# Threshold search split between VectorE and ScalarE: sums of signs in place of matmul folds

### Which function is being tuned?

```python
x_norm = xn / jnp.maximum(jnp.linalg.norm(xn, axis=-1, keepdims=True), 1e-12)
mean_sim = jnp.einsum('nbl,mbl->nm', x_norm, x_norm) / B
k = max(int(N * 0.3), 1)                       # N = 512
_, idx = jax.lax.top_k(mean_sim, k + 1)
...                                            # mask: the first k that are not the node itself
A = jnp.where(mask, mean_sim, 0)
deg = A.sum(axis=0)
dinv = jnp.where(deg > 0, jax.lax.rsqrt(deg), 0)
An = dinv[:, None] * A * dinv[None, :]
xw = jnp.einsum('nbl,lo->nbo', xn, weight)
out = jnp.einsum('sd,sbl->dbl', An, xw) + bias
```

### What was edited?

The folds go. In each round VectorE counts chunks 0 and 1 and ScalarE counts chunks 2 and 3, by an activation with Sign whose accumulator sums +1 and -1 over the row; candidates carry a half, so that no key equals one. VectorE settles the bits of chunks 0 and 1 from its counts and those of 2 and 3 from the sums of signs. The rest of ScalarE's work in that stretch is cut into pieces by `prepare(i)`, one behind the counts of each round; the conversion of the low halves moves there too. The scale of W_O moves into the copy out of its transpose. TensorE does the weight products without folds between them; some banks change.

```diff
-        DEG, MAXES, SPREAD = SB[:, 0:NC], SB[:, P:3 * P], GL
-        XW_FIRST = (WB, YB, TB, VB)
+        DEG, MAXES, SPREAD = GG[:, 0:NC], GG[:, P:3 * P], GL
+        XW_FIRST = (WB, YB, TB, SB)
...
-            def scale_weight(w):
+            def scale_weight(w, chunks):
                 act.wait_ge(wq_ok, 3)
-                sc.activation(raw[w][:], raw[w][:], ACT.Copy, scale=w_mul[:, w:w + 1]).then_inc(w_scaled, 1)
-
-            scale_weight(0)
+                for c in chunks:
+                    sc.activation(raw[w][:, c, :], raw[w][:, c, :], ACT.Copy, scale=w_mul[:, w:w + 1]).then_inc(w_scaled, 1)
+
+            scale_weight(0, range(NC))
...
-            for c in range(NC):
+
+            def low_half(c):
                 sc.activation(offset[:, c, :], low_halves[:, c, :, 0], ACT.Copy,
                               scale=1.0 / (1 << LOW_BITS)).then_inc(low_ready, 1)
...
+                sc.activation(wo_t[:, c, :], TB[:], ACT.Copy, scale=w_mul[:, 3:4]).then_inc(wot_out, 1)
...
-            for w in range(1, 4):
-                scale_weight(w)
-            high_parts(0)
-            turned_wo(0)
-            low_parts(0)
-            for c in range(1, NC):
-                turned_wo(c)
+            def prepare(i):
+
+                if i < 3:
+                    scale_weight(1, (i,))
+                elif i < 5:
+                    high_parts(0, (0, 1) if i == 3 else (2, 3))
+                elif i == 5:
+                    scale_weight(1, (3,))
+                elif i < 8:
+                    low_parts(0, (0, 1) if i == 6 else (2, 3))
+                elif i < 12:
+                    turned_wo(i - 8)
+                elif i < 14:
+                    low_half(2 * i - 24)
+                    low_half(2 * i - 23)
+                elif i < 18:
+                    scale_weight(2, (i - 14,))
+                elif i < 20:
+                    high_parts(1, (0, 1) if i == 18 else (2, 3))
+                elif i < 22:
+                    low_parts(1, (0, 1) if i == 20 else (2, 3))
+                elif i < 24:
+                    evacuate_first_xw(i - 22)
+                elif i == 24:
+                    make_h(2, 2, 0, (NG // 2 + 1) * 16)
+                elif i == 26:
+                    make_h(3, 3, 0, (NG // 2 + 1) * 16)
+                elif i == 28:
+                    evacuate_first_xw(2)
+                elif i == 29:
+                    evacuate_first_xw(3)
+
+            def count_signs(keys, cd, i):
+
+                act.wait_ge(tested, i + 1)
+                for c in (2, 3):
+                    sc.activation(compared[:, c, :], keys[:, c, :], ACT.Sign, bias=cd[:, c:c + 1], scale=-1.0,
+                                  accum_out=signs[:, c:c + 1]).then_inc(counted, 1)
+
+            for i in range(HIGH_BITS):
+                count_signs(key_high, cand[0], i)
+                prepare(i)
             for c in range(NC):
                 act.wait_ge(offset_ready, c + 1)
                 sc.activation(offset[:, c, :], offset[:, c, :], ACT.Relu,
                               scale=float(1 << LOW_BITS)).then_inc(offset_pos, 1)
-            make_h(2, 2, 0, (NG // 2 + 1) * 16)
-            evacuate_first_xw(0)
-            make_h(3, 3, 0, (NG // 2 + 1) * 16)
-            evacuate_first_xw(1)
-            evacuate_first_xw(2)
-            high_parts(1)
-            low_parts(1)
-            high_parts(2)
-            low_parts(2)
-            evacuate_first_xw(3)
+            for i in range(HIGH_BITS, HIGH_BITS + LOW_BITS):
+                count_signs(key_low, cand[1], i)
+                prepare(i)
+            high_parts(2, range(NC))
+            low_parts(2, range(NC))
...
-                ve.memset(base[part], 0.0).then_inc(sim_done, 1)
+                ve.memset(base[part], -0.5).then_inc(sim_done, 1)
...
-                    for c in range(NC - 1):
-                        ve.tensor_scalar(compared[:, c, :], keys[:, c, :], b[:, c:c + 1], g[:, c:c + 1], ALU.subtract,
-                                         ALU.is_ge).then_inc(masked, 1)
-                    if i:
-                        ve.tensor_tensor(cd, b, g, ALU.add).then_inc(search, 1)
-                    else:
-                        ve.memset(cd, bit).then_inc(search, 1)
-                    dve.wait_ge(search, n + 1)
-                    c = NC - 1
-                    ve.tensor_scalar(compared[:, c, :], keys[:, c, :], cd[:, c:c + 1], None, ALU.is_ge, ALU.add,
-                                     accum_out=count[:, c:c + 1]).then_inc(search, 1)
+                    ve.tensor_tensor(cd, b, g, ALU.add).then_inc(tested, 1)
+                    dve.wait_ge(tested, rounds + i + 1)
+                    for c in range(2):
+                        ve.tensor_scalar(compared[:, c, :], keys[:, c, :], cd[:, c:c + 1], None, ALU.is_ge, ALU.add,
+                                         accum_out=count[:, c:c + 1]).then_inc(search, 1)
                     ve.tensor_scalar(b, cd, bit - float(int(bit) // 2), None, ALU.subtract).then_inc(search, 1)
-                    dve.wait_ge(folded, rounds + i + 1)
-                    ve.tensor_reduce(count[:, 0:c], SB[:, 0:c * P].rearrange("p (c m) -> p c m", c=c), X,
-                                     ALU.add).then_inc(search, 1)
-                    dve.wait_ge(search, n + 4)
-                    ve.tensor_scalar(g, count, KEEP - 0.5, bit, ALU.is_ge, ALU.mult).then_inc(search, 1)
+                    dve.wait_ge(search, n + 2)
+                    ve.tensor_scalar(g[:, 0:2], count[:, 0:2], KEEP - 0.5, bit, ALU.is_ge, ALU.mult).then_inc(search, 1)
+                    dve.wait_ge(counted, 2 * (rounds + i + 1))
+                    ve.tensor_scalar(g[:, 2:4], signs[:, 2:4], float(N - 2 * KEEP + 1), bit, ALU.is_le,
+                                     ALU.mult).then_inc(search, 1)
                     dve.wait_ge(search, n + 5)
...
-            def fold(i):
-
-                for c in range(NC - 1):
-                    pe.wait_ge(masked, (NC - 1) * i + c + 1)
-                    for p in range(NC):
-                        last = mm(SB[:, c * P:(c + 1) * P], ident_b[:], compared[:, c, p * P:(p + 1) * P], start=(p == 0),
-                                  stop=(p == NC - 1))
-                last.then_inc(folded, 1)
...
-            for piece in range(4):
+            for piece in range(11):
                 gram_of_weights(0, piece)
-            for i in range(HIGH_BITS + LOW_BITS):
-                fold(i)
-                if i < 7:
-                    gram_of_weights(0, 4 + i)
-                elif i == 7:
-                    turn_wo(0)
-                elif i == 8:
-                    take_high_parts(0)
-                elif i < 12:
-                    turn_wo(i - 8)
-                elif i < 23:
-                    gram_of_weights(1, i - 12)
-                    if i == 13:
-                        pe.wait_ge(adj_step, 9)
-                        product_xw(0, 0)
-                    if i == 15:
-                        product_xw(1, 1)
-                    if i == 18:
-                        product_xw(2, 2)
-                elif i == 24:
-                    take_high_parts(1)
-                elif i > 25:
-                    product_wvo((i - 26) // 2, (i - 26) % 2 * 2)
-                    product_wvo((i - 26) // 2, (i - 26) % 2 * 2 + 1)
+            pe.wait_ge(adj_step, 9)
+            product_xw(0, 0)
+
+            pe.wait_ge(sim_done, 3)
+            product_xw(1, 1)
+            turn_wo(0)
+            take_high_parts(0)
+            for k in range(1, NC):
+                turn_wo(k)
+            for piece in range(11):
+                gram_of_weights(1, piece)
+            take_high_parts(1)
+            pe.wait_ge(wot_out, NC)
+            product_xw(2, 2)
+            for n in range(8):
+                product_wvo(n // NC, n % NC)
+            product_xw(3, 3)
             for n in range(8, NC * NC):
                 product_wvo(n // NC, n % NC)
             take_high_parts(2)
             pe.wait_ge(w_lo, 3 * NC)
-            product_xw(3, 3)
```

More of the change, by code:

```diff
@@ L202, in adj_layers @@
         count = carve("small", NC)
+        signs = carve("small", NC)
         count_above = carve("small", NC)
@@ L244, in adj_layers @@
         upper, mirror_mm, sim_done, search, topk = map(sem, ("upper", "mirror_mm", "sim_done", "search", "topk"))
-        masked, folded = sem("masked"), sem("folded")
+        tested, counted = sem("tested"), sem("counted")
         picked, minus_ok = sem("picked"), sem("minus_ok")
@@ L569, in _, with part_of @@
             act.wait_ge(keys_ready, 1)
-            for c in range(NC):
+            def low_half(c):
                 sc.activation(offset[:, c, :], low_halves[:, c, :, 0], ACT.Copy,
                               scale=1.0 / (1 << LOW_BITS)).then_inc(low_ready, 1)
-            def parts_of(w, dst, done, value):
-                for c in range(NC):
+            def part_of(w, dst, done, value, chunks):
+                for c in chunks:
```

(34 more changed lines are left out.)

### Where does the old version spend its time?

One profiled execution on the slowest core, in us unless ns is written; L12 is line 12 of the kernel. 1 busy time (PEld: TensorE's weight loads), 2 busy tenths in 40 slices (PEclk: granted clock), 3 DMA queues, 4 the chain that ended last, 5 costly groups with the idle time before them and its releaser, 6 DMA issues.

```text
span 1109.8 us, 19906 instructions
## 1 busy us (share of the span) xinstructions
PE 1014.9 (91%) x7368; PEld 588.4 (53%) x7388; DVE 797.9 (72%) x1733; ACT 559.3 (50%) x919; POOL 229.7 (21%) x239
## 2 busy tenths in 40 slices
PE   3898998667779999999999999999999999999994
PEld 1454555444535555655555555555555555565552
DVE  7878866999864567667676676767677676767756
ACT  7686775321145454555555454455545455554521
POOL 2554555000311211111121111111111111111100
PEclk9999999989789999999999999999999999999996
DMA  7333720000000002021120202112020210201002
GB/s 260 112 94 108 266 77 1 1 1 1 0 1 2 1 1 77 1 77 39 39 77 1 77 1 77 42 36 77 1 77 1 76 44 34 77 1 39 13 27 76
DMA packets 27908, 55.87 MB, mean 50 GB/s; under 512 B 1061, under 2 KB 1189, under 8 KB 27813
## 3 DMA queue, kind: packets, MB, share of 16 engines
q1 hardware_dynamic: 27812, 54.60, 14.4%
HBM read 37.81 MB, written 16.78 MB: 49 GB/s over the span
## 4 chain that ended last, share of the span: by engine, by line
PE 55%; issue 10%; POOL 2%; DVE 2%; ACT 2%; ACTq 0%; POOLq 0%
PE bank L1242 17%; PE bank L1243 17%; PE bank L1244 17%; PE bank L1492 2%; PE bank L1440 2%; POOL arena L403 1%; ACT arena L686 1%; POOL arena L427 1%; DVE xr L1207 0%; DVE arena L1089 0%; DVE arena L1110 0%; ACT arena L692 0%; ACT arena L545 0%; DVE arena L1185 0%; DVE arena L1161 0%
## 5 line engine op out<-in xcount | busy, mean ns | idle before, releaser
L1242 PE MATMUL bank<-arena 128*128 128x128 f16 (+2 forms) x832 | 195.1, 258 | 6.3 <-DVE arena L1089 3.5
L1243 PE MATMUL bank<-arena 128*128 128x128 f16 (+2 forms) x832 | 194.9, 258 | 0.0
L403 POOL TENSOR_TENSOR arena<-arena 128x512 f16<-128x512 f32 x64 | 79.4, 1241 | 554.4 <-ACT arena L545 491.0
L1244 PE MATMUL bank<-arena 128*128 128x128 f16 (+2 forms) x832 | 190.9, 258 | 0.0
L1089 DVE SCALAR_TENSOR_TENSOR arena<-bank,arena 128x512 f16<-128x512 f32 x128 | 87.9, 686 | 60.6 <-ACT arena L692 60.6
L692 ACT ACTIVATE arena<-bank 128x512 f16<-128x512 f32 x128 | 76.2, 596 | 103.1 <-PE bank L1244 103.0
L679 ACT ACTIVATE arena<-bank,bias_col,undo 128x512 f32<-128x512 f32 x64 | 49.7, 777 | 148.3 <-PE bank L1244 148.3
L1242 PEld LDWEIGHTS bank<-arena 128*128 128x128 f16 x832 | 81.7, 98 | 49.8 <-issue 10.7
L1243 PEld LDWEIGHTS bank<-arena 128*128 128x128 f16 x832 | 81.8, 98 | 35.7 <-issue 1.3
L1242 PE MATMUL bank<-wvo_hi,arena 128*128 128x512 f16 x256 | 97.5, 381 | 0.0
L1243 PE MATMUL bank<-wvo_lo,arena 128*128 128x512 f16 x256 | 97.5, 381 | 0.0
(11 more groups left out here) (259 smaller groups left out, 2244.4 us busy)
## 6 DMA issues: line engine op xcount, KB each, us to landing
xr<-in_x SPq DMA_DIRECT2D x31, 1024.0 KB, 5.4
out_x<-xr SPq DMA_DIRECT2D x15, 1024.0 KB, 4.3
xr<-in_x SPq DMA_DIRECT2D x2, 512.0 KB, 4.2
raw<-in_L_gnn_W_lang SPq DMA_DIRECT2D x1, 1024.0 KB, 7.8
raw<-in_L_gnn_W_grav SPq DMA_DIRECT2D x1, 1024.0 KB, 10.2
raw<-in_L_gnn_W_V SPq DMA_DIRECT2D x1, 1024.0 KB, 13.9
raw<-in_L_gnn_W_O SPq DMA_DIRECT2D x1, 1024.0 KB, 15.5
out_x<-xr SPq DMA_DIRECT2D x4, 256.0 KB, 2.1
```

Source lines behind the costliest of these rows:

```text
L403: gp.tensor_tensor(h_lo[j % 2], hf[j % 2], h_hi[j % 2], ALU.subtract).then_inc(hlo_ok, 1)
L1242: mm(out_, lh, rh, start=start, stop=False, **kw)
L1243: mm(out_, lh, rl_, start=False, stop=False, **kw)
L1244: return mm(out_, ll, rh, start=False, stop=stop, **kw)
```

### What were the times without the change?

| | |
|---|---|
| time, median of 3 | 1113.17 us (1111.75 to 1114.04) |
| profiled execution | 1111.95 us, span 1109.8 us |
| busy share of the span | TensorE 91%, VectorE 72%, ScalarE 50%, GpSimd 21% |
| 193 to 235 us (first search): busy | VectorE 40.43 of 42 us, TensorE 26.94, ScalarE 14.51 |
| 240 to 283 us (second search): busy | VectorE 41.37 of 43 us, TensorE 33.42, ScalarE 4.94 |
| granted TensorE clock in those two | 0.92, 0.96 |

### What happened to the run time?

Faster: a run takes 1.8% less time than it did.

The kernel takes 1093.34 us (1092.80 to 1093.49) against 1112.82 us for the kernel before beside it, a ratio of 0.9824 [0.9807, 0.9841]: 19.5 us faster, where about 11.5 us had been forecast and the stated range ended at 1096.5 us. The profiled span is 1091.0 us for 1109.8.

What follows compares the result with a forecast made beforehand. VectorE's serial search rounds were taken as the bound: about 19.5 us saved, less 6 to 7 for pieces, about 0.7 for low halves and 1 for the clock, net about 11.5 us faster: 1101.5 us, between 1096.5 and 1107.5.

Steps and rivals of the forecast that it cites:

- VectorE's rounds set this stage: Graph stage: VectorE's serial rounds set the time, busy 40.43 of 42 us in the first search; a round lasts 2.70 us.
- the folds had been hidden behind the count: Search rounds: the removed folds on TensorE hid behind VectorE's count; no saving of their own was stated.
- two sign counts: ScalarE in each search round: two counts take about 1.5 to 1.7 us and end about with VectorE's.
- converting the low halves late: In front of the second search: the low halves give back about 0.7 us.
- the bare round: VectorE's new search round: about 2.05 us instead of 2.70, saving 0.65 us each, about 19.5 us in thirty.
- The two counts: VectorE in each new search round: two counts take about 1.45 us of the 2.05 us.
- the pieces on ScalarE: Work behind ScalarE's counts: pieces exceeding a gap of about half a microsecond add 6 to 7 us over thirty rounds.
- the charge for the clock: TensorE's weight products before the degrees: they may run at the lower clock; 1 us was charged.
- saving before its charges: Both searches: 0.65 us saved in each of thirty rounds, about 19.5 us, before anything given back.

### Why was the prediction right in its mechanism and short in its size?

**What made the kernel faster.** The threshold search is thirty rounds in series, and a round was as long as VectorE's own instructions: three mask tests, one count, the reduction of the folds, the verdict, 2.70 us. Handing two chunks to ScalarE replaces tests and reduction by one more count of 0.67 us and a second verdict, and a bare round, one in which ScalarE is not late, becomes 1.95 us. The two searches fell from 82.0 to 63.1 us, which is 18.9 us; with the 0.7 us given back between them, 18.2 of the 19.5 us of gain stand there. It is the share of ScalarE that pays, not the end of the folds: with the folds gone and all four counts on VectorE the kernel took 1125.25 us, 1.2% slower than before; with three on VectorE and one on ScalarE 1108.32 us; with two and two, the change, 1093.34 us; with one and three 1114.61 us, with VectorE waiting 43.9 us for ScalarE.

**Right.** The prediction held that VectorE's rounds set this stage, that the folds had been hidden behind the count, that two sign counts would take 1.5 to 1.7 us and end about with VectorE's two counts (1.52 us from 227.71 us on), that the pieces of weight preparation placed behind ScalarE's counts would lengthen some rounds, and that converting the low halves late would cost about 0.7 us before the second search (0.7 measured: 5.04 us for 4.32).

**Mis-sized: the bare round.** This is the largest term of the miss. The round was put at 2.05 us from recorded durations, a saving of 0.65 us a round. The two counts had been put at 1.45 us; in the trace they take 1.34, since VectorE starts the second 0.67 us after the first, though a count is recorded with 0.74. A candidate follows the last by 1.95 us where ScalarE is not late (227.51 to 229.46 us in the timeline). 0.10 us in thirty rounds is 3.0 us of gain not forecast. The trace of the kernel before had shown it: there too the instruction behind a count of 0.75 us starts 0.67 us after it (196.96 to 197.63 us).

**Mis-sized: the pieces on ScalarE.** The pieces of weight preparation behind ScalarE's counts were charged 6 to 7 us; thirty rounds of 1.95 us would be 58.5 us, the searches took 63.1, so the excess is 4.6 us. Each piece costs what its step exceeds ScalarE's gap by, which is 0.53 us from the end of its two counts to the next candidate. In the timeline of ScalarE after, the first half of a set of high parts steps by 202.03 - 201.09 = 0.94 us:

```profile
201.09 0.25 ACT L586 ACTIVATE tl_hi<-bank 128x128 f16<-128x128 f32 x1
...
202.03 0.73 ACT L644 ACTIVATE arena<-arena 128x512 bf16<-128x512 int16 x1
```

VectorE's verdict on the signs waits for it in that round, and the next candidate comes after 2.37 us:

```profile
201.42 0.17 DVE L986 TENSOR_TENSOR arena<-arena 128x4 f32<-128x4 f32 x1
...
203.59 0.17 DVE L995 TENSOR_SCALAR arena<-arena 128x2 f32<-128x2 f32 x1 [0.34 <-ACT arena L644]
203.79 0.16 DVE L986 TENSOR_TENSOR arena<-arena 128x4 f32<-128x4 f32 x1
```

The longest piece, the rows of a tile, steps by 251.13 - 249.77 = 1.36 us:

```profile
249.77 0.80 ACT L546 ACTIVATE arena<-xr,nmr_h,rstd_h 128x512 f32<-128x512 f32 x1
...
251.13 0.72 ACT L644 ACTIVATE arena<-arena 128x512 bf16<-128x512 uint16 x1
```

and VectorE's round there is 2.78 us:

```profile
250.10 0.16 DVE L986 TENSOR_TENSOR arena<-arena 128x4 f32<-128x4 f32 x1
...
251.64 0.89 DVE L991 TENSOR_SCALAR arena<-arena 128x4 f32<-128x4 f32 x1
...
252.67 0.17 DVE L995 TENSOR_SCALAR arena<-arena 128x2 f32<-128x2 f32 x1
252.88 0.16 DVE L986 TENSOR_TENSOR arena<-arena 128x4 f32<-128x4 f32 x1
```

The last verdict starts at 252.67 us, 0.03 behind the end of ScalarE's second accumulator read (252.45 + 0.19), so ScalarE ends this round. The list of waits does not name it, because VectorE was held by something else meanwhile: the small subtraction at L991 is recorded with 0.89 us where it otherwise has 0.17, and ends 0.03 us after an operation on GpSimd does (251.35 + 1.15). In the kernel before, in which ScalarE counts nothing, the same kind of subtraction is stretched in the same way. Why the two engines meet is not shown, only that they do. First GpSimd in the kernel after, then GpSimd and VectorE in the kernel before:

```profile
251.35 1.15 POOL L404 TENSOR_TENSOR arena<-arena 128x512 f16<-128x512 f32 x1 [58.33 <-ACT arena L550]
```

```profile
242.46 1.15 POOL L403 TENSOR_TENSOR arena<-arena 128x512 f16<-128x512 f32 x1 [5.04 <-ACT arena L549]
242.70 0.94 DVE L965 TENSOR_SCALAR arena<-arena 128x4 f32<-128x4 f32 x1
```

By itself that stretch would have cost about 0.7 us of the 0.83 (an estimate: the first verdict starts 0.80 us behind the subtraction's start, where it is 0.12 elsewhere), so the two causes lie over each other here. The piece alone is enough: with one chunk on VectorE and three on ScalarE, where no subtraction is stretched, the same two rounds last 3.48 us for 2.66, which is 0.82 more.

Two such rounds at 0.83 us over the bare round, four of the former kind at 0.42, one with two low halves at 0.50 and eight weight scalings at 0.07 make 4.4 of the 4.6 us; the second halves, which the prediction charged too, lay free in the gap. With scaling, parts and rows of tiles cut to one column the selection started 3.8 us earlier, where these rows give 2 x 0.83 + 4 x 0.42 + 8 x 0.07 = 3.9; the two stretched subtractions were gone there as well, since GpSimd's operations fell on counts.

**Wrong: the charge for the clock.** One microsecond was charged because weight products on TensorE at its lower clock might bring the degrees later behind the last bit. The net is nothing: from the last bit to the end of the degrees it took 19.80 us for 19.78. But the clock did slow the products, and the degrees do wait for them. TensorE had been idle for 12.1 us before its last stretch of work ahead of the degrees, which begins at 252.65 us; it was granted 0.50 there until about 257, and the first sixteen weight products took 8.54 us (253.88 to 262.42), where the next sixteen, at 1.00, took 7.08. What the prediction missed is on the other side of the sum. In the kernel before the degrees waited for the products as well, and with three chunks on VectorE and one on ScalarE, where the products are early, the degrees end 19.13 us behind the last bit, against 19.74 before and 19.76 after: both kernels pay about 0.6 us, an estimate from these three. And the change moved twelve small matmuls, 1.25 us in the kernel before, from between the products and the degrees to ahead of the products, which makes up for products that end 1.2 us later behind the last bit (8.66 us for 7.45). That the two cancel is luck.

**Left over.** The thirty rounds before took 82.0 us and not 30 x 2.70 = 81, so there was 1 us more to gain than the prediction took; the stretched subtraction at 242.70 us above makes one of them 3.47 us long, which is 0.77 of it. The four terms, 3.0 us of bare rounds, about 1.9 of pieces (6.5 charged, 4.6 measured), 1.0 of the charge for the clock and 1.0 here, make 6.9 of the 8 us by which the forecast fell short. Behind the start of the selection the six profiled kernels took between 828.6 and 830.1 us, 829.8 before and 829.0 after; 0.8 us of the gain in span stands there, inside that scatter, and its cause was not tried.

**Luck.** The forecast had 19.5 us of saving before its charges, and 19.5 us is what was measured. That is chance: the bare rounds saved 0.75 us each, 22.5 us in thirty, and the pieces and the low halves took part of it back.

### What carries over to other kernels?

When a serial chain bounds a stage, add up start-to-start steps of the row's neighbours, not recorded durations: thirty rounds turned 0.1 us of overlap into 3 us. Share such a chain with the engine that has idle time until both end together, and try one step to either side: one chunk more on either engine cost about 15 us or more here. Work fitted behind the shared engine's part is free only up to its gap, so cut the pieces to the gap's length; a piece of 0.94 us behind a gap of 0.53 cost 0.42. Shortening a chain brings the work beside it closer to its end: here with the pieces cut short the searches ended 3.8 us earlier and the degrees behind them 2.8, since they had to wait for weight products.

### What did the runs show of the hardware?

An accumulator read on ScalarE is recorded with 0.19 us but moves the next activation by only 0.09; a count with sum on 512 columns steps by 0.71 us on ScalarE and 0.67 on VectorE, so the two engines are nearly equal in it. A small addition or subtraction on VectorE that meets a 128x512 operation of GpSimd is recorded until that operation ends, without a wait in the list: 0.94 us in the kernel before, 0.89 after and 1.09 with three chunks on VectorE, for instructions that otherwise take 0.16 or 0.17; each ends 0.02 to 0.03 us behind the GpSimd operation. The counts with a sum show nothing of it (0.74 us for the one that starts at 236.46 us in the kernel before, inside a GpSimd operation from 236.11 to 237.42). So a list of waits alone shows too little: it names 1.8 us where the rounds lost 4.6, as it leaves out the gaps of 0.07 and the two rounds in which VectorE was held by GpSimd. TensorE, busy for 10.27 of 34.00 us in the second search, was granted a mean clock of 0.60 there; sixteen weight products that began at 0.50, behind 12.1 us of idle time, took 1.5 us longer than the next sixteen at 1.00.
